# Rows of the score operands reordered: each plane's transfer writes 8 partitions 12 apart in place of 8 neighbours

### Which function is being tuned?

```python
q, k = apply_rope(x @ q_w.T + q_b), apply_rope(x @ k_w.T + k_b)   # per head, Dh = 16
probs = softmax(einsum('bhqd,bhkd->bhqk', q, k) * Dh ** -0.5)
x = layernorm(x + (probs @ v) @ out_w.T + out_b)
p = sigmoid(x @ gate_w.T); w, idx = top_k(p / sum(p), 2); w = w / sum(w)
y_e = (silu(x @ gate_e) * (x @ up_e)) @ down_e                     # for each expert e
x = layernorm(x + sum over the two chosen e of w_e * y_e)
```

### Which lines change?

The 96 rows of `stacks` are in another order. Before, a row was (pair of planes, half, dimension of the half), so the 8 dimensions of a plane's half fell on 8 neighbouring partitions. Now a row is (dimension of the half, half, pair): the 8 dimensions fall on partitions 12 apart, from `at` to `at + 84`. Queries and keys have the same order, so every contraction sums the same 96 products in another order. Number, size and source of the transfers are the same.

```diff
-        STACK_AT = (0, 3 * DH, 5 * DH)
+
+        PAIRS = 6
+        PAIR_AT = (0, 3, 5)
...
                 for half in range(2):
                     for n in range(3 - l):
-                        at = (STACK_AT[l] + n * DH if j else STACK_AT[n] + l * DH) + half * HALF
-                        sp.dma_start(stacks[at:at + HALF, b % 3, j], planes[:, b % 2, 2 * j + half, l, :]
+                        at = half * PAIRS + (PAIR_AT[l] + n if j else PAIR_AT[n] + l)
+                        sp.dma_start(stacks[at:QROWS:2 * PAIRS, b % 3, j], planes[:, b % 2, 2 * j + half, l, :]
                                      ).then_inc(s_stack[b % 3], 16)
```

### What did one profiled run look like?

The page is one execution under the profiler, slowest core; times in us unless marked ns, Lnnn a source line. Parts: engine busy times, 40 slices in busy tenths (PEclk is TensorE's granted clock), DMA queues, the critical chain, the costliest instruction groups (busy, mean ns, idle before and its releaser), DMA issues.

```text
span 714.6 us, 14021 instructions
## 1 busy us (share of the span) xinstructions
PE 535.1 (75%) x3784; PEld 389.7 (55%) x3785; DVE 425.3 (60%) x1218; ACT 308.6 (43%) x636; POOL 363.6 (51%) x425
## 2 busy tenths in 40 slices
PE   5244899799699999799998899725999999990000
PEld 3222566567467676577765566413877778770000
DVE  4024567667567767577786575331555545554997
ACT  1102467557457656566775466420333333340000
POOL 3914357557747768578777433540455455451000
PEclk9757799999989999999999899856999999995555
DMA  8687567765764656655657651115545444437722
GB/s 279 73 188 95 115 157 150 104 141 80 116 133 73 149 123 96 142 106 119 127 96 111 119 176 32 53 58 166 143 140 161 131 140 150 137 120 262 291 77 100
DMA packets 101399, 93.37 MB, mean 131 GB/s; under 512 B 8624, under 2 KB 91952, under 8 KB 101040
## 3 DMA queue, kind: packets, MB, share of 16 engines
q1 hardware_dynamic: 93600, 72.41, 45.8%
q0 software_dynamic: 6912, 18.95, 8.5%
q10 hardware_dynamic: 832, 1.32, 0.7%
HBM read 44.08 MB, written 27.36 MB: 100 GB/s over the span
## 4 chain that ended last, share of the span: by engine, by line
PE 50%; SPq 16%; DVE 14%; DMA 9%; issue 5%; ACT 5%; POOL 1%; POOLq 0%; DVEq 0%; ACTq 0%
SPq L292 13%; PE ps_score L1075 11%; PE ps_unit L979 6%; PE ps_unit L958 5%; PE ps_score L932 5%; PE ps_unit L1093 5%; PE ps_max L944 5%; DMA stacks<-planes 4%; PE ps_unit L1001 4%; DVE planes L881 3%; PE ps_score L1067 3%; PE ps_unit L964 2%; DVE negmax L654 2%; DMA stacks<-mT 2%; PE ps_unit L994 2%
## 5 line engine op out<-in xcount | busy, mean ns | idle before, releaser
L654 DVE TENSOR_REDUCE negmax<-ps_max 128x2 f32<-128x512 f32 x256 | 170.5, 685 | 104.0 <-PE ps_max L944 101.7
L482 ACT ACTIVATE probs<-ps_score 128x1024 f32<-128x1024 f32 x128 | 130.5, 1023 | 79.3 <-PE ps_score L932 74.0
L944 PE MATMUL ps_max<-stacks 96*128 96x256 bf16 x512 | 103.3, 287 | 25.9 <-DMA stacks<-planes 23.5
L461 POOL DMA_INDIRECT ys_dram<-planes,answer_i x80 | 76.5, 956 | 86.3 <-DVE planes L848 72.1
L932 PE MATMUL ps_score<-stacks 98*128 98x256 bf16 x512 | 79.9, 281 | 24.7 <-DMA stacks<-mT 24.0
L1075 PE MATMUL ps_score<-wgu,V 128*128 x320 | 87.9, 398 | 0.0
L391 POOL DMA_INDIRECT xs_dram<-x,slot_i x64 | 63.3, 990 | 39.0 <-DVE slot_i L705 22.4
L399 POOL TENSOR_TENSOR rope_b<-rope_b,cst 128x512 f32<-128x512 f32 x32 | 40.7, 1272 | 79.9 <-ACT rope_b L491 79.9
L944 PEld LDWEIGHTS ps_max<-stacks 96*128 96x128 bf16 x512 | 47.6, 101 | 58.6 <-issue 25.3
L958 PE MATMUL ps_unit<-xT_qk,wqk 128*128 128x256 f32 x256 | 68.5, 416 | 13.0 <-ACT rope_b L491 7.8
L979 PE MATMUL ps_unit<-probs,V 128*32 128x256 f32 x1024 | 73.7, 408 | 2.0 <-ACT rope_b L491 1.7
(11 more groups left out here) (121 smaller groups left out, 869.5 us busy)
## 6 DMA issues: line engine op xcount, KB each, us to landing
stacks<-planes SPq DMA_DIRECT2D x384, 64.0 KB
probs<-xs_dram SPq DMA_DIRECT2D x80, 129.0 KB, 2.1
xT_qk<-in_xT SPq DMA_DIRECT2D x16, 256.0 KB, 4.2
wgu<-in_gup SPq DMA_DIRECT2D x4, 1024.0 KB, 7.1
xT_v<-in_xT SPq DMA_DIRECT2D x16, 256.0 KB, 3.2
xn<-in_x SPq DMA_DIRECT2D x16, 256.0 KB
wgu<-ys_dram SPq DMA_DIRECT2D x4, 1024.0 KB, 11.8
stacks<-ys_dram SPq DMA_DIRECT2D x4, 1024.0 KB, 13.2
```

Of the source, the lines that this page charges most:

```text
L461: pool.indirect_dma_start(out=ys_dram, out_offset=bass.IndirectOffsetOnAxis(ap=answer_i[:, u4:u4 + 1], axis=0), in_=yb[:, u4, :], in_offse ...
L482: nc.scalar.activation(probs[:, slot], ps_score[:, pair % 2], ACT.Exp, scale=SCALE).then_inc(s_exp, 1)
L654: V_.tensor_reduce(negmax[:, :, h // 8, h % 8], ps_max[:, h % 2], X, ALU.max, negate=True).then_inc(s_red, 1)
L944: mm = T.matmul(ps_max[:, head % 2, qt, :], stacks[0:QROWS, b % 3, 0, head, qt * P:(qt + 1) * P], stacks[0:QROWS, b % 3, 1, head, :], star ...
```

### What were the times without the change?

| | |
|---|---|
| median of 3 runs | 721.15 us (715.01 to 724.14) |
| profiled execution: time / span | 716.42 us / 714.6 us |
| busy: PE, DVE, ACT, POOL | 535.1, 425.3, 308.6, 363.6 us |
| mean granted TensorE clock | 0.88 |
| SyncE's and ScalarE's queues together (q1) | 93,600 packets, 72.41 MB, 45.8% of 16 engines' span |
| the chain that ended last: PE, SyncE's queue, DVE, DMA | 50%, 16%, 14%, 9% |

### What happened to the run time?

Run time went down by 6.5%.

With each transfer on partitions 12 apart the kernel took 672.38 us in the median of 4 runs (667.88 to 672.68) against 719.65 us for the kernel before (4 runs): a ratio of 0.9355, 95% interval 0.9297 to 0.9413. The profiled execution took 672.68 us with a span of 670.8 us, 43.8 us less than the span of before.

The account below looks back on a forecast made before the run. The prediction took the attention stage as bound in turn by TensorE's work and the score operands' arrival; of 47.5 us of TensorE waits three quarters, 36 us, would go, 721 - 36 = 685 us, range 662 to 710.

Parts of the forecast that it names:

- 36 us of TensorE's waits: Attention stage: the share of TensorE's waits counted as won, three quarters of 47.5 us, taking 721 us to 685 us.
- The main cause: Plane-to-stack transfers: 24 of 64 KB per batch, 1.1 us each; 8 neighbouring partitions reach two ports, partitions 12 apart eight.
- The landings: Score operands' arrival after a batch's last issue: from 8 us to about 3 us with writes spread over 85 partitions.
- The rate: Plane-to-stack transfers fall to the rate of their issue: 24 x 0.614 = 14.7 us per batch.
- The room for a batch: Attention stage: a batch takes 25 us, well above the 14.7 us predicted for its 24 transfers.
- The sum: Whole kernel: three quarters of TensorE's 47.5 us of waits are won, expert stage untouched, 721 - 36 = 685 us.
- 47.5 us of waits: TensorE's waits, 23.5 us for planes and 24.0 us for maxima, nearly all its 46 us idle in 45:420.
- the missing quarter: Part of TensorE's 47.5 us of waits not counted as won: VectorE and ScalarE turns and the start take it back.
- The way to slower: Plane transfers: strided issues cost 1.15 us, 24 take 27.6 us against 25, 16 batches add 42 us, 763 us; slower 0.04.

### Why was the prediction right, and what its sum left out?

The prediction was 685 us from 721 us, by 36 us of TensorE's waits; measured were 672.38 us against 719.65 us, 47.3 us less.

**The main cause: right.** The transfers of the score operands were slow because each wrote to too few of the groups of partitions, the ports, over which SBUF takes writes. The prediction had the groups from the Trainium skill, "SBUF — State Buffer", section "Door 1: The DMA port swizzle": 8 neighbouring partitions reach two ports, partitions 12 apart eight. The runs agree: measured alone and issued from two queues, 16 transfers of 64 KB to one set of 8 neighbours take 25.5 us, and 8.6 us when the 8 partitions are 12 apart. In the kernel before, the 24 transfers of a batch took 23.9 us on average and up to 29.3 us from first issue to last landing, about 1.0 us each where the prediction had read 1.1; TensorE can do a batch in 22.9 us, so they were late in some batches, and everything on the same DMA engines landed late with them. With 12 apart they took 18.0 to 20.1 us. With 8 partitions 4 apart, a stretch of only 29 partitions but again 8 ports, the kernel took 672.68 us, so the width of the stretch is not the cause. With half of the transfers left out from the fourth batch on, but the rest still to neighbours, it kept the cadence of the changed kernel, 294.1 us for 13 batches in place of 323.6 us; their landings were still late, 5.1 to 7.8 us after the last issue, but no longer waited for. Nor is a transfer to neighbours late by itself: with nothing before it, its packets were moved within 1.9 us of the issue, against 1.8 us for 12 apart.

**The landings: right.** The prediction took the landing after the last issue from 8 us to about 3 us; the long one left in the chain took 2.5 us, and over all batches the median went from 5.7 to 2.3 us. It read the late landings of the 8 KB of row maxima (5.5 to 9.8 us) as part of the same backlog. TensorE's 24.0 us of waits for them went to zero with the change, and to 5.9 us when half of the transfers were left out from the fourth batch on, of which 5.5 us lie before that batch.

**The rate: right, with more room than thought.** It took the queue down to its issuing, 0.61 us a transfer. Measured alone, issued by SyncE, 16 transfers with 8 partitions 4 or 12 apart land in 12.1 to 12.5 us, about 0.76 us each; with partitions 2 apart, which reach four ports, it is 12.2 us, and the kernel took 670.57 us. The room for a batch was read as 25 us; without the waits TensorE needs it every 22.9 us.

**The sum: two terms mis-sized, and they add up to the difference.** The prediction counted three quarters of 47.5 us of waits, and gave as the reason for the missing quarter that VectorE and ScalarE would take a share back, and the start. It also took the 47.5 us for nearly all of TensorE's 46 us of idle time between 45 and 420 us. That reading was wrong: the longest wait, 17.7 us before the first product of batch 0, ended at 45.5 us, before nearly all of that stretch, and in the stretch the two waits are 29.8 us.

Of the waits 33.3 us went: all 24.0 us for the maxima, and 9.3 us of 23.5 us for the planes. The 36 us were near, but not by the shares that the prediction gave. Almost all that stayed is the start (14.2 us in two waits, while batches 0 and 1 come through); the waits for VectorE's and ScalarE's results grew only from 5.5 to 6.0 us and from 2.1 to 3.8 us on the lines that have most of them. And the waits for the planes gave their share at batch 0 alone (17.7 to 7.9 us; before batch 1 the wait even grew, from 4.8 to 6.3 us). From batch 2 on they had been 0.9 us in all, and the waits for the maxima 19.3 us.

The term that was left out is TensorE's busy time, 535.1 us before and 523.4 us after: 11.7 us for the same instructions. After a wait of 5.8 us the granted clock of the kernel before was 0.61 for 7 us, and 16 products took 1.94 us in place of 1.07; without the waits it stays at 1.00 from 70 us to 395 us. From batch 2 to batch 15 alone the busy time fell from 291.8 to 281.6 us, and with the halved transfers, which have no such waits there either, it is 281.6 us too. 33.3 + 11.7 = 45.0 us, against 43.8 us between the two spans; the rest is in the waits that grew.

**The way to slower: did not come.** It needed issues of 1.15 us to a strided destination; they take 0.612 us against 0.614 us.

### What carries over to other kernels?

When a transfer to a few partitions is slow, or issues stretch and small transfers on the same engines land late, look at which partitions it writes, and choose a row order in which each transfer reaches as many write ports as it can (for 8 rows, steps of 4 or 12 partitions reached eight here, a step of 2 four, neighbours two; 32 apart was no better than adjacent); for a contraction the row order is free. It pays until the issues set the rate, here at four ports already with rows 2 apart, and only where what is waited for lands too late: the same neighbours cost nothing when a batch had half as many transfers. Count a wait of TensorE that goes with what it does to the clock behind it, not only with its own length.

### What did the runs show of the hardware that was not expected?

- With both queues issuing, one port takes 16 x 64 KB in 42 to 47 us, 22 to 25 GB/s with the landing included; two ports in 24 to 26 us (4 rows 32 apart, 8 neighbours). The Trainium skill, "Advanced Engine Details and Errata", section "DMA Bandwidth Details", states 27.2 GB/s for a port, and the measured rates lie below it.
- Partitions 32 apart are nearly as bad a pair as neighbours (42.1 and 45.7 us), 64 apart as good a pair as 4 apart (26.6 us each).
- Measured alone, transfers to 2 rows had about two packets under way at once, those to 4 rows about five, those to 8 neighbours about ten (an estimate from the packets' durations). So 2 rows 4 apart take 26.6 us although their packets are as short, 27 ns, as those of the fastest patterns.
- Transfers one behind the other on one queue overlap when they write different ports: issued by SyncE alone, the places of the kernel before took 18.5 us, 16 transfers to one set of neighbours 25.6 us.
- At four ports the patterns of 8 rows differ: with both queues 12.0 us at 2 apart, 13.5 at 16 and 15.1 at 8. No run tells why.
